# Group 6's copy ahead of the early weights, and the bias as three bf16 rows

## The chip, the cores and the metric

The kernel runs on one core of one Trainium2 chip. The metric is the device time of one execution in microseconds (us), the median of several runs.

## The reference

Four graph layers act in turn on x (4096 nodes, 128 features) with one adjacency matrix adj (4096 by 4096, zeros and ones). Each is followed by a residual sum and a layer norm over the features.

```
x = layernorm(x + L0(x, adj)); x = layernorm(x + L1(x, adj))
x = layernorm(x + L2(x, adj)); x = layernorm(x + L3(x, adj))

L0: lin = standardised(x @ W.T + b);  D^-1/2 (adj + I) D^-1/2 @ lin
L1: softmax over the neighbours of (adj * (x @ Hv)), times x
L2: weights from sensitivity(adj) where adj < 1;  weights @ (x @ W + B)
L3: h = relu(adj @ x @ gcn_w + gcn_b); layer norm over features, ln_g, ln_b
    then a Mamba block: xz = h @ w_in, a causal convolution of 4 taps, silu,
    dt/B/C from u @ w_xp, softplus(dt), a scan of 16 states over the 4096 nodes,
    y * silu(z), @ w_out
```

For an adjacency of zeros and ones the third layer adds nothing that its layer norm doesn't express by a rescaling of the variance, and the kernel folds it into the norm after layer two (L886). It checks that the matrix is of that kind and that the scores of the second layer have a small enough range; if not, it goes to a general path that doesn't run here. Layer one below is L0, layer two is L1, and the Mamba stage is L3.

## The kernel before, in words

**Load stage.** The adjacency streams in as 128 pieces of 128 by 1024. VectorE makes bf16 zeros and ones of them, TensorE transposes them and the result stays on chip as fp8 (`big`, seen as `at8`). Fp32 operands of the adjacency products are split into three bf16 parts (high, middle, low) that are added up in PSUM.

**Layer one.** The 4096 nodes form NC = 8 groups of 512. `acc(k)` is the PSUM bank with the product for group k. TensorE works through a list `entry(g, k, jb)`; when group k's product is complete it raises `f_mm`. ScalarE then copies the bank to SBUF (`turned_out(k)`, L599 to L605, raises `f_ev`), and TensorE transposes it back (`back(k)`, L480 to L486, raises `f_bk`). TensorE's order at the end is: group 6's last entries, back(5), the first four blocks of group 7 (12 matmuls), back(6), the other 84 of group 7's matmuls, then layer two's first group, and then back(7).

VectorE's `rows_in(k)` (L769) adds the rows to x and takes their mean and variance (`f_var`). GpSimd makes scale and bias of the norm from them (L393 to L398, `f_rstd`). ScalarE's `norm(k)` (L566) applies them, four instructions. VectorE's `score(k)` (L757) takes each node's score with Hv (`f_sc`). After group 4, VectorE and GpSimd find the range of the first 16 blocks' scores (L401, an all-reduce over the partitions, `f_all`), from which VectorE forms the shift of the softmax (L829, `f_sh`).

**The operand of layer two.** `weight(i)` (L607) is ScalarE's exponential of the scores for one of three sets of groups: 0 to 3, 4 and 5, 6 and 7. VectorE's `weight_columns(i)` (L795) puts the weights as three bf16 columns into z2, by way of `wr`. `weighted(g)` (L805) multiplies two groups of x with the weights, ScalarE's `parts(g)` (L614) casts the high and middle parts, VectorE's `rest_of(g)` (L812) forms the remainders, and its last step raises `e_z`, once per group.

TensorE's layer two (`neighbours`, L522) takes six row blocks group by group of z2, 24 matmuls per group, each group after its `e_z`. Then it takes the other 26 row blocks, 32 matmuls each.

Each engine runs its instructions in the order in which they are written; semaphores hold them across engines. ScalarE's order in the turn is: copies 0 to 5, each followed by the norm of the group before, then weight(0), copy 6, norm(5), parts(0), norm(6), parts(2), copy 7, weight(1) and so on (L621 to L636). VectorE's is: rows_in(0 to 5) with the scores of the group before, shift, rows_in(6), weight_columns(0), weighted(0), score(5), rest_of(0), weighted(2), rest_of(2), rows_in(7) and so on (L822 to L845).

**Mamba stage.** The nodes go through in 8 chunks k of 512, each with 16 turns, one for each state n. In a turn ScalarE makes the decay (L1776), GpSimd or VectorE the products with B and C (L1818, L1826, L1872), VectorE the scan (L1865), and TensorE adds the states' outputs up with an identity matmul (L1664). Between these, chunk k+1 is prepared step by step (`steps`, and PE_STEPS at L2050), and TensorE makes the adjacency products of chunk k+2 or k+3 (L907). ScalarE evicts such a product in front of the step "hT" (L1685, L1697); the scan's first turns of the next chunk stand behind that on ScalarE.

One step of the preparation is "h" on TensorE (L1605 to L1616): a matmul puts the bias gcn_b into all rows of the bank PB, and four products with gcn_w are added to it. ScalarE's relu L1690 reads the sum. For chunks k from 1 the step stands in turn 13 of the chunk before, or in the prologue ahead of the first turn for k = 1. `gbbc` holds gcn_b on all 128 partitions in fp32. `sel` holds on its partitions 0 to 95 three copies of a 32 by 32 identity, in bf16; `PB` and `osb` are a bank and a buffer of SBUF.

Of the kernel before, what the change touches and what calls it, by code (L numbers as in the profile page):

```python
# [7 lines left out]
ALU = mybir.AluOpType  # L8
# [3 lines left out]
BF16 = mybir.dt.bfloat16  # L12
# [4 lines left out]
P = 128  # L17
N = 4096
D = 128
T = N // P  # L20
# [42 lines left out]
def build(nc, x, adj, W0, b0, Hv, W2, B2, gcn_w, gcn_b, ln_g, ln_b, w_in, conv_w, conv_b, w_xp,  # L63
          w_dt, b_dt, A_log, D_skip, w_out, out):
    with ExitStack() as ctx:
        def sb(name, shape, dt=F32):
            return ctx.enter_context(nc.sbuf_tensor(name, shape, dt))
# [25 lines left out]
        w0T = sb("w0T", [P, P])  # L93
# [18 lines left out]
        ones_f = sb("ones_f", [1, P])  # L112
# [7 lines left out]
        srow = sb("srow", [P, T])  # L120
        norm0 = sb("norm0", [P, 2])
        shift = sb("shift", [P, 1])
        wr = sb("wr", [P, T])
        bcol = sb("bcol", [P, 1])
        near = sb("near", [1, 2])
        srange = sb("srange", [P, 4])
# [184 lines left out]
        def front():  # L311
            with nc.Block() as block:  # L312
# [239 lines left out]
                def _(act):  # L552
# [46 lines left out]
                    def turned_out(k):  # L599
                        act.wait_ge(f_mm, k + 1)  # L600
                        if k == 0:
                            act.wait_ge(q_rdy, NPIECES)
                        if k >= 2:
                            act.wait_ge(f_bk, k - 1)
                        nc.scalar.copy(ytmp[k % 2], acc(k)[:, :]).then_inc(f_ev, 1)  # L605
# [12 lines left out]
                                act.wait_ge(e_res, index(h))  # L618
                                nc.scalar.copy(z2[:, 4 * h:4 * h + 4, i * D:(i + 1) * D], v4(tmp(h)[i])).then_inc(e_hi, 1)

                    for k in range(6):  # L621
                        turned_out(k)
                        if k >= 1:
                            norm(k - 1)
                    weight(0)
                    turned_out(6)
                    norm(5)
                    parts(0)
                    norm(6)
                    parts(2)  # L630
# [20 lines left out]
                def _(dve):  # L651
# [176 lines left out]
                    dve.wait_ge(f_all, 1)  # L828
                    nc.vector.tensor_scalar(shift[:, 0:1], srange[:, 2:3], -1.0, None, ALU.mult).then_inc(f_sh, 1)  # L829
                    rows_in(6)  # L830
                    weight_columns(0)
                    weighted(0)
                    score(5)
                    rest_of(0)
                    weighted(2)
                    rest_of(2)
# [340 lines left out]
        def transposed(G, count, what):  # L1177
# [3 lines left out]
            with nc.Block() as block:  # L1181
# [28 lines left out]
                def _(pe):  # L1210
# [25 lines left out]
        names = ("ax_ps ax_sb h_ps h_rdy hvar hrstd hn hT_ps hT_sb xz_ps xz_sb conv_rdy carried u_rdy dbc_ps "  # L1236
                 "dtr_rdy bc_rdy dt_ps sp_abs sp_exp sp_ln dt_rdy dtu_rdy b_ps b_rdy c_ps cs_rdy dA_rdy dBu_rdy scanned kept "
                 "prod_v prod_p summed yz_rdy o_ps o_read ovar orstd o_rdy o_out osb_free A_rdy "
                 "cw_in wk_rdy stage_rdy bc_out sp_p sp_a zs_rdy hpow opow lnc_rdy").split()
        m = {n: sem("m_" + n) for n in names}  # L1240
        b_in = [sem(f"m_b_in{i}") for i in range(BUFS)]
        c_in = [sem(f"m_c_in{i}") for i in range(BUFS)]
# [284 lines left out]
        def fast_mamba(m):  # L1527
# [8 lines left out]
            osb = qf[:, 0:CH]  # L1536
# [66 lines left out]
            def pe_prep(pe, k, step):  # L1603
                o = own(k)
                if step == "h":  # L1605
                    pe.wait_ge(m["ax_sb"], k + 1)
                    if k:
                        pe.wait_ge(m["sp_abs"], 2 * NH * k)
                    if k >= 3:
                        pe.wait_ge(m["o_read"], k - 2)  # L1610
                    nc.tensor.matmul(PB[:, :], ones_f[0:1, :], gbbc[0:1, :].unsqueeze(1).broadcast_to([1, 4, P]),
                                     start=True, stop=False)
                    for q in range(4):
                        last = nc.tensor.matmul(PB[:, q * P:(q + 1) * P], axs[k % 2][:, q * P:(q + 1) * P], gw[:, :],  # L1614
                                                start=False, stop=(q == 3))
                    last.then_inc(m["h_ps"], 1)  # L1616
                elif step == "hT":
                    pe.wait_ge(m["hn"], k + 1)
                    for q in range(4):
                        last = nc.tensor.transpose(PB[:, q * P:(q + 1) * P], hbuf[:, q * P:(q + 1) * P], ident[:, :])  # L1620
                    last.then_inc(m["hT_ps"], 1)
                elif step in ("z0", "z1"):
                    i = int(step[1])
                    if i == 0:
                        pe.wait_ge(m["hT_sb"], k + 1)
                    else:
                        pe.wait_ge(m["xz_sb"], 3 * k + 1)
                    nc.tensor.matmul(PB[:, :], win[:, DI + i * P:DI + (i + 1) * P], hT, start=True, stop=True)\
                        .then_inc(m["xz_ps"], 1)
                elif step in ("x0", "x1"):  # L1630
                    i = int(step[1])
                    pe.wait_ge(m["xz_sb"], 3 * k + 2 + i)
                    for j in range(K):
                        last = nc.tensor.matmul(PB[:, :], wink[:, j, i * P:(i + 1) * P], h_all[:, j:j + CH],  # L1634
                                                start=(j == 0), stop=(j == K - 1))
                    last.then_inc(m["xz_ps"], 1)
                elif step == "dbc":
                    pe.wait_ge(m["u_rdy"], NH * k + NH)
                    for h in range(NH):
                        last = nc.tensor.matmul(PB[0:6 * S + R, :], wxp3[:, h, :], o["u"][h],  # L1640
                                                start=(h == 0), stop=(h == NH - 1))
                    last.then_inc(m["dbc_ps"], 1)
                else:
                    h = int(step[2])
                    if h == 0:
                        pe.wait_ge(m["stage_rdy"], k + 1)
                    else:
                        pe.wait_ge(m["sp_abs"], 2 * NH * k + 2)
                    nc.tensor.matmul(PB[:, :], wdt[:, h * P:(h + 1) * P], o["stage"][6 * S:6 * S + R, :],  # L1649
                                     start=True, stop=True).then_inc(m["dt_ps"], 1)  # L1650
# [243 lines left out]
            with nc.Block() as block:  # L1894
# [126 lines left out]
                @block.vector  # L2021
                def _(dve):
                    seq = Chain(dve, mam_seq)
                    nc.vector.memset(h_all[:, 0:K - 1], 0.0).then_inc(m["carried"], 1)
                    dve.wait_ge(m["cw_in"], 16)
                    for j in range(K):
                        nc.vector.tensor_tensor(wink[:, j, :], win[:, 0:DI], cw_all[:, :, j], ALU.mult)\
                            .then_inc(m["wk_rdy"], 1)
                    for step in ("stats", "a", "bc"):
                        dve_prep(dve, seq, 0, step)  # L2030
                    for k, step in [s for t in range(-4, 0) for s in steps(DVE_STEPS, t)]:
                        dve_prep(dve, seq, k, step)
                    for t in range(TN):
                        c, n = t // S, t % S
                        dve_scan(dve, t)
                        for k, step in steps(DVE_STEPS, t):
                            dve_prep(dve, seq, k, step)
                        if not is_pool(t):
                            dve_product(dve, t)
                        if n == 0 and c:  # L2040
                            dve_gate(dve, seq, c - 1)
                        if n == 12 and c:
                            dve_out(dve, seq, c - 1)
                    dve_gate(dve, seq, NC - 1)
                    dve_out(dve, seq, NC - 1)
# [62 lines left out]
```

## Time and profile before

| | us |
|---|---|
| timed runs, median of 3 | 1180.6 (1180.17 to 1182.0) |
| the profiled execution's own time | 1187.2 |
| its span | 1185.2 |
| TensorE (PE) busy | 1032.6, 87% |
| VectorE (DVE) busy | 822.2, 69% |
| ScalarE (ACT) busy | 589.9, 50% |
| GpSimd (POOL) busy | 555.1, 47% |

The span is cut at the first and last instruction of the profiled execution, and its own time is what a timer gave for the same execution. PEld is TensorE's loading of the stationary operand. A busy share is an average over stages with different limits. The load stage lasts to about 270 us, layer one's rest to 368, layer two to 538, and the Mamba stage begins at 557.

In a timeline, each line has the start, the duration, the engine, the source line, the operation and its operands; "[idle before <-releaser]" is how long the engine stood still in front of it and what ended that. A fp32 matmul has two records (x2), one for each pass.

### The profile page before, as it was taken

What the parts mean: (1) busy time and instruction counts of PE and PEld (TensorE: products, weight loads), DVE (VectorE), ACT (ScalarE), POOL (GpSimd) and SP (SyncE); (2) the same over time, 40 slices, a digit from 0 to 9 for tenths busy, and PEclk for the clock granted to TensorE, in tenths of its full rate; (3) what the DMA queues carried; (4) which work ended last, traced back from release to release, by engine and by line L of the source; (5) the groups of instructions that cost most, each with busy time, mean ns of one, the idle gap of its engine ahead of it and who ended that gap; (6) DMA issues with size and microseconds to landing.
All of it is one profiled execution on the core that took longest, in us unless ns stands there. A gap on an engine that the chain in (4) does not pass through costs nothing.

```text
span 1185.2 us, 14517 instructions
## 1 busy us (share of the span) xinstructions
PE 1032.6 (87%) x4822; PEld 521.9 (44%) x4822; DVE 822.2 (69%) x1402; ACT 589.9 (50%) x1206; POOL 555.1 (47%) x551
## 2 busy tenths in 40 slices
PE   4786789999979999999987889999999999687573
PEld 3454455554435555554433343434444343333231
DVE  4768889991176654442017678988978888898984
ACT  3557777880034111111155647666575766666541
POOL 0000000000031000000008889989898998999992
PEclk9676789999989999999997999999999999888887
DMA  8748888970000000000012333433433443444441
GB/s 277 236 143 281 286 287 287 320 243 1 1 1 10 1 1 1 1 1 19 1 47 97 120 114 124 145 116 127 121 139 116 139 135 111 131 142 149 134 128 34
DMA packets 64384, 141.18 MB, mean 119 GB/s; under 512 B 8745, under 2 KB 13617, under 8 KB 64305
## 3 DMA queue, kind: packets, MB, share of 16 engines
q1 hardware_dynamic: 64304, 140.22, 36.0%
q8 instruction: 39, 0.64, 0.2%
q14 instruction: 41, 0.33, 0.1%
HBM read 137.57 MB, written 2.62 MB: 118 GB/s over the span
## 4 chain that ended last, share of the span: by engine, by line
PE 25%; POOL 14%; issue 9%; DVE 2%; ACT 1%; POOLq 0%; ACTq 0%; DVEq 0%
PE bank L1664 10%; PE bank L907 9%; POOL z L1818 6%; POOL z L1826 3%; POOL big L1818 2%; PE bank L1634 2%; POOL big L1826 1%; PE bank L1649 1%; DVE bank L1865 1%; POOL big L1802 1%; PE bank L1640 1%; PE bank L1675 1%; DVE z L1872 1%; POOL mst L1792 1%; PE bank L1614 1%
## 5 line engine op out<-in xcount | busy, mean ns | idle before, releaser
L1818 POOL TENSOR_TENSOR z<-big 128x512 f32<-128x512 f32 x184 | 230.4, 1294 | 11.4 <-PE bank L1664 11.0
L1664 PE MATMUL bank<-z,ident 128*128 128x512 f32 x368 | 189.4, 648 | 40.2 <-DVE z L1872 34.4
L1776 ACT ACTIVATE bank<-big,alog 128x512 f32<-128x512 f32 x256 | 166.5, 685 | 40.1 <-DVE big L1854 24.1
L907 PE MATMUL bank<-big,z 128*128 128x512 fp8e4 x768 | 174.7, 381 | 1.0 <-PEq L312 1.0
L524 PE MATMUL bank<-z,big 128*128 128x388 bf16 x1024 | 169.5, 327 | 0.0
L475 PE MATMUL bank<-big,z 128*128 128x512 fp8e4 x672 | 163.8, 390 | 0.1
L579 ACT ACTIVATE z<-z 128x1024 f32<-128x1024 uint32 x128 | 134.7, 1054 | 41.1 <-DVE q_mem L660 40.9
L1865 DVE TENSOR_TENSOR_SCAN bank<-bank,state,z 128x512 f32<-128x512 f32 x94 | 116.8, 1282 | 42.7 <-POOL z L1818 17.7
L731 DVE CAST big<-bank 128x1024 fp8e4<-128x1024 bf16 x96 | 117.0, 1220 | 32.3 <-PE bank L499 31.0
L1664 PEld LDWEIGHTS bank<-z,ident 128*128 128x128 f32 x368 | 72.8, 204 | 135.1 <-issue 60.2
L524 PEld LDWEIGHTS bank<-z,big 128*128 128x128 fp8e4 x1024 | 99.1, 97 | 69.9
L499 PE MATMUL bank<-ident_bf,q_mem 128*128 128x128 bf16 x1024 | 92.3, 244 | 39.5 <-DVE q_mem L660 39.1
L907 PEld LDWEIGHTS bank<-big,z 128*128 128x128 bf16 x768 | 74.4, 98 | 100.5 <-issue 21.3
L1865 DVE TENSOR_TENSOR_SCAN z<-bank,state,z 128x512 f32<-128x512 f32 x90 | 110.6, 1269 | 11.4 <-issue 5.2
L1826 POOL TENSOR_TENSOR z<-z,big 128x512 f32<-128x512 f32 x90 | 113.6, 1298 | 9.2 <-ACT state L1758 9.1
L389 POOL TENSOR_TENSOR dinv<-deg,neg_half 128x4 f32<-128x4 f32 x8 | 10.8, 1344 | 217.1 <-DVE deg L696 217.1
L499 PEld LDWEIGHTS bank<-ident_bf,q_mem 128*128 128x128 bf16 x1024 | 75.4, 110 | 74.0 <-DVE q_mem L660 57.4
L475 PEld LDWEIGHTS bank<-big,z 128*128 128x128 bf16 x672 | 64.6, 100 | 65.8 <-issue 6.1
L1818 POOL TENSOR_TENSOR big<-big 128x512 f32<-128x512 f32 x72 | 90.6, 1298 | 0.2
L660 DVE TENSOR_SCALAR q_mem<-z 128x1024 bf16<-128x1024 f32 x128 | 85.4, 683 | 3.4 <-PE bank L499 2.5
L1664 PE MATMUL bank<-big,ident 128*128 128x512 f32 x144 | 73.9, 641 | 15.8 <-DVE big L1872 15.8
L409 POOL TENSOR_TENSOR st_b<-miss,neg_half 128x4 f32<-128x4 f32 x8 | 8.1, 1015 | 141.0 <-DVE miss L886 141.0
(210 smaller groups left out, 1280.5 us busy)
## 6 DMA issues: line engine op xcount, KB each, us to landing
z<-in_adj_dram SPq DMA_DIRECT2D x128, 512.0 KB, 4.8
big<-bc_rows SPq DMA_DIRECT2D x256, 256.0 KB, 3.4
out_dram<-q_mem SPq DMA_DIRECT2D x8, 256.0 KB, 2.5
z<-in_L_gnn_conv_w_dram SPq DMA_DIRECT2D x1, 512.0 KB, 3.7
bc_rows<-big SPq DMA_DIRECT2D x8, 64.0 KB, 3.0
win<-in_L_gnn_w_in_dram SPq DMA_DIRECT2D x1, 256.0 KB, 2.6
wout<-in_L_gnn_w_out_dram SPq DMA_DIRECT2D x1, 128.0 KB
big<-in_L_gnn_W_dram SPq DMA_DIRECT2D x1, 64.0 KB, 1.8
```

The source lines that it names most:

```text
L475: last = nc.tensor.matmul(acc(k)[:, :], z, at8[:, 4 * k:4 * k + 4, jb, :], start=(jb == 0 and part == 0), stop=(jb == T - 1 and part == 2))
L499: last = nc.tensor.transpose(bank[p % 2][:, :].bitcast(BF16)[:, b * P:(b + 1) * P], q01[:, p % 2, b * P:(b + 1) * P], ident_bf[:, :])
L524: last = nc.tensor.matmul(row_bank(r)[:, 0:ZW], at8[:, r, jb, :], z2[:, jb, 0:ZW], start=(jb == 0), stop=(jb == T - 1))
L579: nc.scalar.activation(a, a.bitcast(U32), ACT.Copy, scale=2.0 ** -23, accum_out=miss[:, p:p + 1]).then_inc(bits_sum, 1)
L660: nc.vector.tensor_scalar(q01[:, p % 2, :], a, 1.0, None, ALU.is_equal).then_inc(q_rdy, 1)
L731: nc.vector.tensor_copy(big[:, p * PW:(p + 1) * PW], bank[p % 2][:, :].bitcast(BF16), saturate=False)\
L907: last = nc.tensor.matmul(l3_bank(k)[:, :], z1[:, jb, part * D:(part + 1) * D], at8[:, 4 * k:4 * k + 4, jb, :], start=(i == 0), stop=(i == ...
L1664: nc.tensor.matmul(Y[h][:, :], ident[:, :], w_pairs[pair(t)][h], start=first_of_chunk(t), stop=last_of_chunk(t)).then_inc(m["summed"], 1)
L1776: nc.scalar.activation(decay(t, h)[:, :], own(c)["dt"][h], ACT.Exp, scale=Aneg[:, h, n:n + 1])\
L1818: nc.gpsimd.tensor_tensor(w_pairs[pair(t)][h], own(c)["dtu"][h], bs[t % BUFS], ALU.mult)\
L1826: nc.gpsimd.tensor_tensor(w, w, cs_[s % BUFS], ALU.mult).then_inc(m["prod_p"], 1)
L1865: nc.vector.tensor_tensor_scan(w if is_pool(t) else dA, dA, w, state[:, h, n:n + 1], ALU.mult, ALU.add)\
```

## The change

Four edits.

1. ScalarE: copy 6 and norm(5) now stand before weight(0), in the loop with the others.
2. VectorE: score(5) stands in front of weight_columns(0) instead of behind weighted(0).
3. `wr` is no buffer of its own any more but a part of w0T, and bias3 is another part, 96 partitions by 128 elements in bf16.
4. The bias of step "h" enters TensorE as one bf16 matmul over 96 rows. At the start of the Mamba stage VectorE splits gcn_b into three bf16 parts, in partitions 0 to 31, 32 to 63 and 64 to 95 of bias3. The stationary operand is the first column of sel, repeated 128 times with step 0; it is 1 in partitions 0, 32 and 64, so the three parts are added. In chunk 0 TensorE waits for `bias_rdy` in front of it.

```
-        wr = sb("wr", [P, T])
+        wr = w0T[:, D // 2:D // 2 + T]
+        bias3 = w0T[0:96, 0:D // 2].bitcast(BF16)
...
-                    for k in range(6):
+                    for k in range(7):
                         turned_out(k)
                         if k >= 1:
                             norm(k - 1)
                     weight(0)
-                    turned_out(6)
-                    norm(5)
                     parts(0)
...
                     rows_in(6)
+                    score(5)
                     weight_columns(0)
                     weighted(0)
-                    score(5)
                     rest_of(0)
...
-                    nc.tensor.matmul(PB[:, :], ones_f[0:1, :], gbbc[0:1, :].unsqueeze(1).broadcast_to([1, 4, P]),
-                                     start=True, stop=False)
+                    if k == 0:
+                        pe.wait_ge(m["bias_rdy"], 1)
+                    nc.tensor.matmul(PB[:, :], sel[:, 0:1].broadcast_to([96, P]),
+                                     bias3[:, :].unsqueeze(1).broadcast_to([96, 4, P]), start=True, stop=False)
...
                     nc.vector.memset(h_all[:, 0:K - 1], 0.0).then_inc(m["carried"], 1)
+                    left = osb[0:96, 0:P]
+                    seq(nc.vector.tensor_copy(bias3[:, :], gbbc[0:96, :]))
+                    seq(nc.vector.tensor_tensor(left, gbbc[0:96, :], bias3[:, :], ALU.subtract))
+                    seq(nc.vector.tensor_copy(bias3[32:64, :], left[32:64, :]))
+                    seq(nc.vector.tensor_copy(bias3[64:96, :], left[64:96, :]))
+                    seq(nc.vector.tensor_tensor(left[64:96, :], left[64:96, :], bias3[64:96, :], ALU.subtract))
+                    nc.vector.tensor_copy(bias3[64:96, :], left[64:96, :]).then_inc(m["bias_rdy"], 1)
                     dve.wait_ge(m["cw_in"], 16)
```

## Rows read from the trace of the kernel before

**Rows 1.** Windows: stretch, length, busy PE, PEld, DVE, ACT, POOL, granted clock, DMA.
```profile
330.00:341.50 11.50, 9.67 (x48) 4.63 (x48) 10.71 (x59) 5.61 (x14) 4.98 (x12) 1.00 0.01 3
...
347.40:350.80 3.40, 3.40 (x10) 1.73 (x11) 2.21 (x11) 0.00 (x0) 0.00 (x0) 0.50 0.00 0
```

**Rows 2.** Timeline of TensorE from 335 to 420 us.
```profile
338.76 2.75 PE L475 MATMUL bank<-big,z 128*128 128x512 fp8e4 x12
347.37 1.12 PE L484 MATMUL bank<-ident,z 128*128 128x128 f32 x4 [5.86 <-ACT z L605]
348.28 16.99 PE L475 MATMUL bank<-big,z 128*128 128x512 fp8e4 x72
...
368.37 4.12 PE L524 MATMUL bank<-z,big 128*128 128x388 bf16 x24
372.33 0.60 PE L484 MATMUL bank<-ident,z 128*128 128x128 f32 x4
```

**Rows 3.** Timeline of ScalarE from 335 to 400 us.
```profile
340.12 1.65 ACT L569 ACTIVATE xs<-xs,miss,st_b 128x128 f32<-128x128 f32 x4 [1.91 <-POOL miss L398]
346.54 0.31 ACT L612 ACTIVATE st_a<-srow,shift 128x16 f32<-128x16 f32 x1 [4.77 <-DVE shift L829]
346.75 0.57 ACT L605 COPY z<-bank 128x512 f32<-128x512 f32 x1
355.32 1.65 ACT L569 ACTIVATE xs<-xs,miss,st_b 128x128 f32<-128x128 f32 x4 [8.00 <-POOL miss L398]
356.87 0.60 ACT L619 CAST z<-z 128x512 bf16<-128x512 f32 x1
```

**Rows 4.** Timeline of GpSimd from 335 to 400 us.
```profile
345.87 0.37 POOL L401 PARTITION_ALL_REDUCE srange<-srange  x1 [5.79 <-issue]
353.41 0.29 POOL L393 TENSOR_TENSOR st_a<-miss,lnc 128x4 f32<-128x4 f32 x1 [7.17 <-issue]
...
355.08 0.20 POOL L398 TENSOR_TENSOR miss<-miss,st_b 128x4 f32<-128x4 f32 x1
```

**Rows 5.** Waits of GpSimd from 783 to 852 us: total, times, longest.
```profile
POOL z L1826 <- ACT state L1758: 3.6, 1, 3.6
```

**Rows 6.** Chain of waits from 755 to 858 us: start, duration, what.
```profile
756.20 1.05 PE bank L1611 x2
...
824.77 1.05 PE bank L1611 x2
...
826.91 2.59 PE bank L907 x12
829.50 1.72 PE bank L1664 x4
```

**Rows 7.** Chain of waits from 1000 to 1060 us.
```profile
1026.18 2.45 POOL z L1818 x2
```

**Rows 8.** Timeline of VectorE from 335 to 400 us.
```profile
351.29 0.07 DVE L799 MEMSET z<- 128x16 bf16 x1
...
352.35 0.69 DVE L809 TENSOR_TENSOR z<-xs,st_a 128x512 f32<-128x512 f32 x1
...
357.33 0.08 DVE L761 DVE_READ_ACCUMULATOR2_ANT srow<- 128x1 f32 x1
357.58 0.69 DVE L815 TENSOR_TENSOR z<-z 128x512 f32<-128x512 f32 x1 [0.17 <-ACT z L619]
...
358.95 0.69 DVE L819 TENSOR_TENSOR z<-z 128x512 bf16<-128x512 f32 x1
...
381.94 1.29 DVE L819 TENSOR_TENSOR z<-z 128x512 bf16<-128x512 f32 x2
```

**Rows 9.** Page, costliest groups: source line, engine, form, count, busy us, mean ns, idle.
```profile
L907 PEld LDWEIGHTS bank<-big,z 128*128 128x128 bf16 x768 | 74.4, 98 | 100.5 <-issue 21.3
```

**Rows 10.** Timeline of TensorE from 536 to 636 us.
```profile
628.39 1.11 PE L1620 MATMUL bank<-ident,z 128*128 128x128 f32 x4 [9.36 <-ACT z L1694]
```

**Rows 11.** Timeline of VectorE from 536 to 636 us.
```profile
561.34 2.20 DVE L2027 TENSOR_TENSOR z<-win,z 128x256 f32<-128x256 f32 x4 [3.81 <-DMA z<-in_L_gnn_conv_w_dram]
```

More of the change, by code:

```diff
@@ L1238, in build @@
                  "prod_v prod_p summed yz_rdy o_ps o_read ovar orstd o_rdy o_out osb_free A_rdy "
-                 "cw_in wk_rdy stage_rdy bc_out sp_p sp_a zs_rdy hpow opow lnc_rdy").split()
+                 "cw_in wk_rdy stage_rdy bc_out sp_p sp_a zs_rdy bias_rdy hpow opow lnc_rdy").split()
         m = {n: sem("m_" + n) for n in names}
```

## The prediction, made before the changed kernel was run

> **What bounds the kernel now.** I read the busy shares by slice first, then the windows of the turn from layer one to layer two, then each engine's rows there, then the chain of waits and the idle time in the Mamba stage.
>
> In the turn from layer one to layer two TensorE sets the end. It runs at full clock until 341.5 us, stands still until 347.4, and then works at half clock until 350.8 [rows 1]. The stop of 5.86 us stands before the transposes of group 6 (L484), which wait for ScalarE's copy L605 [rows 2]. From 348.28 on TensorE has no idle time: layer one's rest, then layer two's L524 from 368.37. The rows of layer two follow it, so whatever is gained at the start of L524 moves everything up to the Mamba stage.
>
> ScalarE could have copied group 6 much earlier. It finished its normalisation of group 4 at 341.77 and then stood in front of weight(0) until 346.54, because the shift comes from GpSimd's all-reduce [rows 3, 4]. The copy was queued behind it. Group 6's product was complete before 338.8, where TensorE goes on with (7,7,0 to 3) [rows 2].
>
> GpSimd has a fixed course here: the all-reduce starts 5.79 us after its last operation, and the next operation, on group 5, another 7.17 us after that; group 5's scale is there at 355.28 [rows 4]. Nothing in the change moves GpSimd's part.
>
> In the Mamba stage TensorE and GpSimd share the path. In each chunk from 715 to 983 GpSimd waits once, 3.6 us, for a state that follows on TensorE's end of the next adjacency product [rows 5]; the chain between two such points is TensorE without a break, with both passes of L1611 on it [rows 6]. Near 1028 the chain is GpSimd's [rows 7].
>
> **Part one, the copy of group 6 in front of the early weights.** Nothing is added; the order changes on ScalarE (copy 6, norm 5, then weight 0) and on VectorE (score 5 ahead of weight_columns 0).
>
> Copy 6 starts behind norm(4), as ScalarE's L619 began 1.55 us after the start of the norm ahead of it (355.32, 356.87 [rows 3]): 340.12 + 1.55 = 341.67. TensorE's transposes follow a copy's start by 0.62 (347.37 - 346.75), so at 342.3 instead of 347.4: 5.1 us. TensorE's idle time shrinks from 5.86 to about 0.8, which is 5.86 less those 5.1. In 330 to 341.5 TensorE was busy for 9.67 of 11.5 us, so it had 1.8 us of such gaps, and was granted 1.00 throughout; from 347.4 to 350.8, behind the long stop, it was granted 0.50 [rows 1]. So the half clock should go too: those 3.4 us hold the work of 1.7. TensorE would reach layer two at 368.4 - 5.1 - 1.7 = 361.6.
>
> What is late next is z2, the operand of layer two. ScalarE now does norm(5) at 355.32 and weight(0) only behind it, at 356.87 [rows 3] instead of 346.54. VectorE ends score(5) at 357.41 and starts weight_columns at 357.5 [rows 8]. The columns took 1.06 us (351.29 to 352.35), the products 0.61 each, so the products start at 358.56 and 359.17. ScalarE's first copy follows at 359.3, VectorE's difference 0.71 behind at 360.0, ScalarE's second at 360.7, VectorE's last at 361.37 (the paces between 356.87 and 358.95 [rows 3, 8]). e_z 1 falls at about 362.05. TensorE waits 0.5 us and does group 0 of L524 in 3.97 (24 at 0.165 [rows 2]), up to 366.05.
>
> The next thing late is the copy of group 7. ScalarE stands in order: after parts(0) at 361.9, norm(6) takes 1.65, to 363.4; parts(2) and its second half behind VectorE's difference end at 366.0; copy 7 starts there, and TensorE's last transposes at 366.65 instead of 372.33 [rows 2]. That is 5.7 us, and this is the term I use, not the 6.8 of TensorE's own stretch. Behind it all is as before, moved: in the old trace the group that needs weight(1) has its z2 (e_z 5) at 382.6 [rows 8], 10.3 behind these transposes; TensorE needs it 12.4 behind them (0.44, then three groups of 3.97). Cover 2.1 us. VectorE is free at 366.8, before it is wanted for rows_in(7) at 367.3.
>
> If ScalarE's chain were a microsecond slower, one microsecond of the 5.7 goes. Ends of the term: 4.4 (each of the two new waits 0.6 us longer) and 6.8 (no new wait at all).
>
> The rule that speaks against it: short idle times between groups of matmuls, in a kernel that cycles through PSUM banks, make the clock swing between its two levels (the Trainium skill, TensorE: Matmul & The Clock Gate, A second HAM failure mode: psum-queue depth-cycling). By that rule the 1.7 us come back behind the idle at 342, and part one gives 4.5 (rival E); by the rows of 330 to 341.5 it gives 5.7.
>
> **Part two, the bias.** L1611 was one fp32 matmul per chunk in two passes, 1 row by 512 columns: 1.05 us until L1614 [rows 6]. Two such passes with a full stationary operand take 0.86 (L1664, 1.72 for four), so 0.19 is a weight load that isn't covered. The new one is a single bf16 pass, 96 rows. No matmul of before has its form. Lower bound: L907, 12 in 2.59, 0.216 each [rows 6]; L524 gives the same per column for a bf16 moving operand (0.165 for 388 [rows 2]). Upper bound: 1.05, no gain, if an incomplete stationary operand with step 0 is dear. I take 0.216 plus one uncovered bf16 load of 0.1 [rows 9], 0.32: it is nearest to L907, and the 1 row matmul shows the uncovered load. Gain 0.73 each, between 0 and 1.0 (0.216, and the 0.19 of the next load covered too).
>
> The Trainium skill (TensorE: Matmul & The Clock Gate, Back-to-back issue gap) gives about 131 ns per N=512 matmul in a stream with loads. By it the bias is 0.23 and the gain 0.82 each, 0.5 us more in sum; the 0.216 of these rows speaks against it.
>
> Which of the eight count: chunk 0 (565.4; its row is as those of rows 6), where TensorE has no idle time from 557.5 to 619 and the later preparations wait for it; chunks 2 to 6 (683.5, 756.2, 824.8, near 893 and 962), on the chain. Chunk 1's at 616.8 doesn't: TensorE waits 9.36 us behind it [rows 10]. Chunk 7's, near 1028, lies where GpSimd holds the chain [rows 7]. Six by 0.73 is 4.4 us. GpSimd's wait in chunks 3 to 6 falls from 3.6 to 2.9 and doesn't become the bound [rows 5].
>
> The six small VectorE operations start at the Mamba stage's start, 557.5, and by the nearest row (128x512 in 0.69; these have a quarter of the elements) take at most 0.35 each, 2.1 together. VectorE waits for a DMA until 561.34 [rows 11], and TensorE's new wait is at 565.4: cover 1.7 us and 5.8 us. Behind the waiting matmul on TensorE stand L1614 and all later products; ScalarE's L1690 waits for those. Without cover they would cost up to 2.1 us once. I count nothing. The move of wr into w0T changes no time.
>
> **Sum.** 5.7 + 4.4 = 10.1 us. The profiled execution took 1187.2 us for a span of 1185.2, so it should come to 1177.1. The three timed runs have their median at 1180.6, 6.6 below; the same difference gives 1170.5.
>
> **Rivals.**
> Bias not cheaper (A): the 96 row matmul costs about what two passes did. For it: uncovered loads at incomplete operands; against: L907's 0.216. Only part one: 1174.9.
> The turn gives little (B): ScalarE's and VectorE's new order makes z2 later by some 4 us more than computed. For it: weight(0) moves from 346.54 to 356.9 and the whole preparation of z2 hangs behind it; against: each step's pace is in rows 3 and 8. Part one 1.5, sum 5.9: 1174.7. If both A and B hold, 1179.
> More than computed (C): no new waits (6.8) and the bias at 0.216 with the load of L1614 covered too (1.0 each, six times): 12.8 in sum, 1167.8.
> Clock (E): the short idle times left in the turn cost the clock again. TensorE runs 3.4 us at 0.50 behind the gap at 342, arrives at 363.3 and is 1.2 behind z2. For it: the half clock stood behind the stop of 5.86; against: 1.00 in the stretch with gaps up to 0.8 [rows 1]. Part one 4.5, sum 8.9: 1171.7, inside the forecast's own range. The rule of the Trainium skill named in part one is this case.
> Slower (D): group 5's scale now stands in front of the whole of z2, where it had stood in front of its second half. Were GpSimd to stand still once more between the all-reduce and that scale, for as long as both of its idle times (5.79 + 7.17 = 12.96), all of it would reach TensorE: 12.96 - 10.1 = +2.9, 1183.5. It decides from 10.1 us on, that is, group 5's scale after 365.4 instead of 355.28. For it: the two idle times are the largest unexplained ones here [rows 4]; against: the timed runs agree within 1.8 us, and GpSimd's sequence is unchanged.
>
> **How the numbers follow.** Forecast 0.64, A 0.10, B 0.10 (both together 0.03 of these), C 0.07, E 0.05, D 0.04. The forecast's own range is 1168.5 to 1172.5. With C's beginning and with A and B the range is 1167.5 to 1175.5; left out are parts of C, the combination and D. A measurement of this kernel can tell 0.2%, 2.4 us, from nothing. Faster than that 0.91, within 0.05, slower 0.04.
>
> **What would show it.** Before group 6's L484 an idle time of 0.8 instead of 5.86, and 1.00 granted at 348; L401 and L393 at their old times; L612 at about 356.9; the first L524 at 362.1 with a short wait in front, the last L484 of the turn at 366.7; layer two's end 5.7 earlier. L1611's line as one pass of some 0.3 us; the chunk period 67.8 instead of 68.56. Wrong it would be if L524 waited 2 us or more, if a clock of 0.5 came behind 342, or if the chunk period stayed.

## The result and the profile after

| | before | changed kernel |
|---|---|---|
| timed runs, first set, median | 1180.38 (4 runs, 1176.12 to 1182.0) | 1164.8 (4 runs, 1161.59 to 1167.1) |
| ratio, 95% interval | | 0.9869 [0.9842, 0.9896] |
| second set | 1180.37 (22 runs) | 1166.4, ratio 0.9891 [0.987, 0.9913] |
| third set | 1179.83 (11 runs) | 1161.54, ratio 0.9855 [0.9829, 0.9881] |
| the profiled execution, and its span | 1187.2, 1185.2 | 1163.6, 1161.7 |

It is faster, by 15.6 us in the first set and 14.0 and 18.3 in the others. The forecast was 1170.5, 10.1 us less, with a range from 1167.5.

The timeline of TensorE in the turn, changed kernel (start, duration, what; in brackets the idle time in front and its releaser). Source lines are one or two off from before: L485 is L484, L525 is L524, L606 is L605.

```profile
330.86 0.66 PE L485 MATMUL bank<-ident,z 128*128 128x128 f32 x4 [0.78 <-ACT z L606]
331.36 2.75 PE L476 MATMUL bank<-big,z 128*128 128x512 fp8e4 x12
334.89 0.66 PE L485 MATMUL bank<-ident,z 128*128 128x128 f32 x4 [0.78 <-ACT z L606]
335.38 15.70 PE L476 MATMUL bank<-big,z 128*128 128x512 fp8e4 x72
...
354.28 4.12 PE L525 MATMUL bank<-z,big 128*128 128x388 bf16 x24
358.63 0.66 PE L485 MATMUL bank<-ident,z 128*128 128x128 f32 x4 [0.23 <-ACT z L606]
```

The stop of 5.86 us in front of group 6's transposes [rows 2] is 0.78, the 72 matmuls behind it take 15.70 instead of 16.99, and the half clock of [rows 1] is gone. The place behind group 6's transposes lies at 335.4 us here, in the first of these windows of the changed kernel (length, busy time of PE, PEld, DVE, ACT, POOL, granted clock, DMA):

```profile
330.00:341.50 11.50, 9.95 (x50) 4.87 (x50) 8.62 (x49) 2.92 (x7) 2.03 (x5) 1.00 0.01 1
341.50:347.40 5.90, 5.90 (x29) 2.67 (x28) 0.00 (x0) 0.00 (x0) 1.64 (x5) 1.00 0.00 0
347.40:350.80 3.40, 3.40 (x18) 1.56 (x16) 2.22 (x14) 1.85 (x5) 1.60 (x4) 1.00 0.00 0
```

The absolute times don't line up with before: group 5's transposes, the first line above, lie at 330.86 us and lay at 338.27. What lies in front of them, the load stage and the first part of layer one, is called the load stage from here on. Over the 17 traces of this study it ended between 326.5 and 341.9 us; the 7 with the old place of `wr` have a mean of 331.7, the 10 with the new one 332.2. So stages are compared by their lengths.

ScalarE in the same stretch, timeline, beside [rows 3]:

```profile
347.40 1.65 ACT L570 ACTIVATE xs<-xs,miss,st_b 128x128 f32<-128x128 f32 x4 [12.57 <-POOL miss L399]
348.95 0.29 ACT L613 ACTIVATE st_a<-srow,shift 128x16 f32<-128x16 f32 x1
351.41 0.62 ACT L620 CAST z<-z 128x512 bf16<-128x512 f32 x1 [2.16 <-DVE z L808]
...
358.00 0.58 ACT L606 COPY z<-bank 128x512 f32<-128x512 f32 x1
```

And GpSimd, beside [rows 4]:

```profile
338.33 0.37 POOL L402 PARTITION_ALL_REDUCE srange<-srange  x1 [5.64 <-issue]
345.60 0.19 POOL L394 TENSOR_TENSOR st_a<-miss,lnc 128x4 f32<-128x4 f32 x1 [6.90 <-issue]
...
347.17 0.20 POOL L399 TENSOR_TENSOR miss<-miss,st_b 128x4 f32<-128x4 f32 x1
```

As forecast, weight(0) (L613) stands behind norm(5) now, and the operand of layer two hangs behind both. From the end of group 5's scale to the last transposes it is 358.63 - 347.37 = 11.3 us; the prediction had 11.4 (366.65 - 355.28). GpSimd's two stops were 0.4 us shorter in this execution.

The four traces of the changed kernel show what the turn hangs on. The last transposes started 11.25 or 11.26 us behind group 5's scale in each, and GpSimd's second stop (6.90, 7.07, 7.39 and 7.73 us) puts the turns in order: 27.77, 27.86, 28.16 and 28.53. With the first stop added, each turn is 15.2 us longer than the two stops. The longest stop and the wait in front of layer two that goes with it, timelines of GpSimd and TensorE in after_4, a later trace of the changed kernel:

```profile
346.47 0.19 POOL L394 TENSOR_TENSOR st_a<-miss,lnc 128x4 f32<-128x4 f32 x1 [7.73 <-issue]
355.14 4.12 PE L525 MATMUL bank<-z,big 128*128 128x388 bf16 x24 [0.71 <-DVE z L818]
```

The bias in the Mamba stage, chain of waits, changed kernel, beside [rows 6]:

```profile
804.82 0.22 PE bank L1612
805.04 0.89 PE bank L1615 x8
805.93 2.59 PE bank L906 x12
```

Before, the bias took 1.05 us and the products with gcn_w behind it 1.09. Now it is 0.22 and 0.89: 1.03 us less, where 0.73 was forecast. GpSimd's wait per chunk in the middle chunks [rows 5] fell from 3.6 to

```profile
POOL z L1827 <- ACT state L1759: 2.6, 1, 2.6
```

and the chunk period from 68.56 to 67.50 us.

**Where the time went, by stage.** Lengths in us, each read as the difference of two starts in a trace; means of four traces of before and four of the changed kernel, with the extremes where they differ by more than 0.3.

| stage | before | changed | less by |
|---|---|---|---|
| group 5's transposes to the last ones of layer one | 34.18 (33.8 to 34.9) | 28.08 (27.8 to 28.5) | 6.1 |
| to the Mamba stage | 185.17 | 185.24 | -0.1 |
| Mamba prologue, to GpSimd's first product (L1802) | 62.32 | 61.30 | 1.0 |
| to chunk 2's bias | 63.34 (62.5 to 63.7) | 62.92 (62.0 to 63.6) | 0.4 |
| to chunk 3's bias | 72.28 (71.1 to 72.7) | 71.31 (70.0 to 71.8) | 1.0 |
| to chunk 6's bias | 205.64 | 202.49 | 3.2 |
| to the end | 224.10 (223.4 to 224.8) | 221.48 (220.6 to 222.4) | 2.6 |
| sum | 847.0 | 832.8 | 14.2 |

The bias is in four of these stages: once in the prologue, once up to chunk 3, three times up to chunk 6, once in the last, 6.2 in all. The turn's 6.1 and the bias's 6.2 leave 1.9 us, and they sit at the start and at the end of the Mamba stage. The 1.03 us can be read in the prologue and from chunk 3's bias to chunk 6's; in the stage before and in the last one the scatter between executions is as large as one bias.

### The profile page after: what moved, and what is told of

It reads as the page before. It is cut to its first block, busy times and chain, and to the rows that moved or that the text cites. A ratio compares the mean times of both kernels' runs of the same rounds, so it can differ in the third digit from the quotient of the medians.

```text
span 1161.7 us, 14508 instructions
## 1 busy us (share of the span) xinstructions
PE 1014.3 (87%) x4814; PEld 515.2 (44%) x4814; DVE 823.6 (71%) x1408; ACT 589.8 (51%) x1206; POOL 554.5 (48%) x551
## 4 chain that ended last, share of the span: by engine, by line
PE 23%; POOL 17%; issue 10%; DVE 2%; ACT 1%; POOLq 0%; ACTq 0%; DVEq 0%
PE bank L906 9%; PE bank L1665 9%; POOL z L1819 7%; POOL z L1827 4%; POOL big L1819 3%; POOL big L1827 2%; PE bank L1635 1%; PE bank L1676 1%; PE bank L1650 1%; POOL big L1803 1%; PE bank L1641 1%; DVE bank L1866 1%; POOL mst L1793 1%; PE bank L1615 0%; DVE z L1873 0%
## 5 line engine op out<-in xcount | busy, mean ns | idle before, releaser
L525 PE MATMUL bank<-z,big 128*128 128x388 bf16 x1024 | 169.5, 327 | 0.0
L525 PEld LDWEIGHTS bank<-z,big 128*128 128x128 fp8e4 x1024 | 99.0, 97 | 70.0 <-issue 0.2
L1866 DVE TENSOR_TENSOR_SCAN z<-bank,state,z 128x512 f32<-128x512 f32 x90 | 110.5, 1269 | 10.3 <-issue 5.1
L390 POOL TENSOR_TENSOR dinv<-deg,neg_half 128x4 f32<-128x4 f32 x8 | 10.7, 1342 | 210.0 <-DVE deg L695 210.0
```

Of the source, the lines that this page charges most:

```text
L525: last = nc.tensor.matmul(row_bank(r)[:, 0:ZW], at8[:, r, jb, :], z2[:, jb, 0:ZW], start=(jb == 0), stop=(jb == T - 1))
L1866: nc.vector.tensor_tensor_scan(w if is_pool(t) else dA, dA, w, state[:, h, n:n + 1], ALU.mult, ALU.add)\
```

## The experiments

**The same two kernels again.** No edit.

> The kernel before, unchanged, for a second profile. Theory S (sizes): the turn gave 6.3 us and the bias 1.03 us in each of six chunks, 12.5 in all; what the profiles differ by beyond that (7.4 us in the load stage, 3.3 us of half clock in the first chunks of the Mamba stage) is scatter between executions. By S this kernel's ratio to before is 1.000 within 0.2%, and its load stage and its clock dips lie elsewhere than in the first profile: group 5's transposes back (L484) come at another time than 338.27 by some us. Rival T (clock): the dips at 656 and 702 us belong to the old kernel's rhythm and return at the same places, 1.7 and 1.6 us each.

Measured: 1180.0, ratio 0.9995 [0.997, 1.002]. Group 5's transposes came at 327.32 us instead of 338.27, and the load stage of this trace was shorter than that of three of the changed kernel's four traces. So the 7.4 us by which the first two traces differ there are no effect of the change. Of T's two places one came back and one didn't: the granted clock was 0.69 from 645.5 to 651.0 us, which is the place of 656 in the first trace, and 1.00 from 691.4 to 696.0, the place of 702, where it had been 0.63.

> The changed kernel, unchanged, for a second profile and a firmer ratio. S: 12.5 us less than before, ratio 0.9894; T: 12.5 plus 3.3, ratio 0.9866, and again no half clock between 605 and 700 us. Rival L (layout): dropping the buffer wr moved what lies behind it and shortens the load stage, so that group 5's transposes come near 331 us again; S has them anywhere between 328 and 340.

Measured: 1166.4, ratio 0.9891 [0.987, 0.9913], group 5's transposes at 327.00. L has fallen: old and new layout give the same load stages (327.3 and 327.0 in this pair). S's 12.5 us lie in the interval, T's 15.8 just outside; the third set, 0.9855, has it the other way round. T's second part fell: between 682.8 and 687.0 us this trace has a granted clock of 0.59.

**The turn alone**, as a diff against before.

```
-                    for k in range(6):
+                    for k in range(7):
                         turned_out(k)
...
-                    turned_out(6)
-                    norm(5)
...
+                    score(5)
                     weight_columns(0)
                     weighted(0)
-                    score(5)
```

> Only the new order in the turn (ScalarE's copy 6 and norm 5 ahead of weight 0, VectorE's score 5 ahead of the weight columns); wr and the fp32 bias as before. S: 6.3 us less, 1174, ratio 0.9947, and from group 5's transposes back to the last ones of the turn 27.8 us instead of 34.1. T: the same, with the half clock in the first Mamba chunks still there. L: the same 6.3, no gain in the load stage.

Measured: 1169.96, ratio 0.9913 [0.989, 0.9937], 10.3 us. The turn took 27.77 us, as forecast here, 6.4 less than before's mean. But the kernel gained more than the 6.3 us of S, and the lower end of the interval (7.4) is above it.

**The bias alone**, with wr inside w0T and the turn as before.

```
-                    nc.tensor.matmul(PB[:, :], ones_f[0:1, :], gbbc[0:1, :].unsqueeze(1).broadcast_to([1, 4, P]),
-                                     start=True, stop=False)
+                    nc.tensor.matmul(PB[:, :], sel[:, 0:1].broadcast_to([96, P]),
+                                     bias3[:, :].unsqueeze(1).broadcast_to([96, 4, P]), start=True, stop=False)
```

> Only the bias as three bf16 rows, with wr inside w0T; the turn's order as before. S: 6 chunks x 1.03 = 6.2 us less, 1174, ratio 0.9948. T: 6.2 + 3.3 = 9.5 less, ratio 0.992, if the shorter bias is what keeps the clock up. L: 6.2 and several us more out of the load stage. The forecast's own term (0.73 each) would be 4.4.

Measured: 1169.32, ratio 0.9923 [0.99, 0.9945], 9.1 us. Chunks 3 to 6 take 202.57 us (before 205.64) and the prologue 61.30 (62.32), 1.03 per bias. S's 6.2 us lie just outside the interval (6.5 to 11.8 us), T's 9.5 in it; L fell, as group 5's transposes came at 331.13. The turn has its stop again, as its timeline of TensorE shows:

```profile
340.05 1.11 PE L485 MATMUL bank<-ident,z 128*128 128x128 f32 x4 [5.67 <-ACT z L606]
```

The two parts alone give 10.3 and 9.1 by the times, together 19.4, where the whole gives 14 to 18. The intervals are wide enough (7.4 to 13.0, 6.5 to 11.8, and 10.3 to 20.2 over the three sets of the whole) for the parts to add up all the same. Behind the load stage the traces have 9.7 us for the turn alone (mean of three), 10.7 for the bias alone (one trace) and 14.2 for the whole (mean of four). That points to something in each part that isn't added up when they come together, but it isn't shown.

**What of the turn is the copy, and what the weights.** This and all diffs below are against the changed kernel. The copy alone moved, weight(0) stays ahead of norm(5), VectorE's order as before:

```
-                    for k in range(7):
+                    for k in range(6):
                         turned_out(k)
                         if k >= 1:
                             norm(k - 1)
+                    turned_out(6)
                     weight(0)
+                    norm(5)
```

> As the changed kernel, ScalarE's copy of group 6 behind norm 4, but weight(0) ahead of norm 5 and VectorE's order as before: the copy alone moves. S: 0.78 before group 6 stays, the two small waits go (0.3): turn 27.5. My prediction's step, by which the late weights cost 1.1 us in the turn (6.8 against 5.7), has it at 1.1 less than the changed kernel, 26.7. R: 27.8 or more.

Measured: 1164.19, ratio 0.9879 [0.9843, 0.9916]. The turn took 27.27 us; no wait before layer two or the last transposes. S had 27.5, my prediction's step 26.7. The late weights of the changed kernel thus cost 0.5 to 1.3 us against this trace (27.8 to 28.5 in the four), 0.8 on average, of the 1.1 that the prediction gave them. GpSimd's second stop was long in this trace, 7.53 us, and the turn was short even so: only with the late weights does that stop reach TensorE.

And the copy ahead of norm(4):

```
-                    for k in range(7):
+                    for k in range(6):
                         turned_out(k)
+                        if k == 5:
+                            turned_out(6)
                         if k >= 1:
                             norm(k - 1)
                     weight(0)
+                    norm(5)
```

> The changed kernel, but ScalarE copies group 6 right behind group 5's copy, ahead of norm 4; weight(0) stays ahead of norm 5, and VectorE keeps its old order. Theory S (the turn is TensorE's own work plus its waits): the changed kernel waits 0.78 before group 6's transposes, about 0.1 before layer two and 0.23 before the last transposes, 1.1 in all; without them the turn from group 5's transposes to the last ones is 26.7 us instead of 27.8, and the kernel 1.1 us below the changed one, 0.9 thousandths, which the times can hardly tell but the trace can. Rival R (the gain hangs on the weights' order): an early weight(0) pushes norm 5 and group 7's chain back, and the turn is no shorter than 27.8.

Measured: 1162.9, ratio 0.9854 [0.9832, 0.9876]; turn 26.28. TensorE has no idle time before group 6's transposes, in the timeline of this kernel:

```profile
341.89 0.66 PE L485 MATMUL bank<-ident,z 128*128 128x128 f32 x4 [0.78 <-ACT z L606]
342.38 2.75 PE L476 MATMUL bank<-big,z 128*128 128x512 fp8e4 x12
344.97 0.60 PE L485 MATMUL bank<-ident,z 128*128 128x128 f32 x4
```

R has fallen with both: an early weight(0) does no harm. The expectation of 26.7 was a little too long. Run once more beside the changed kernel on one chip:

> The changed kernel beside copy_early_b on one chip. S: ratio 0.989 to 0.990 (12.4 us plus up to 1.9 of clock), turn 27.8 to 28.2, last additions 3.70 or 5.4 by chance.

> ScalarE's copy of group 6 right behind group 5's, weights early, bias as three bf16 rows, again. S: turn 26.3, 1.6 us less than the changed kernel, ratio 0.9015 thousandths lower at about 0.988; if its 0.9854 of the first time comes again and the changed kernel stays at 0.989, something more than the turn is in it.

Measured: the changed kernel 1161.54, ratio 0.9855 [0.9829, 0.9881], turn 28.53; this one 1164.55, ratio 0.9859 [0.9835, 0.9884], turn 26.28. The expectation for the changed kernel missed twice: its interval lies below 0.989, and its turn is above 28.2. In the turn the early copy is 1.8 us better than the mean of the changed kernel's four traces, and 2.3 better than the trace beside it. By the times the two can't be told apart: side by side the changed kernel has the lower median and the ratios overlap nearly whole. The early copy is not shown to beat the changed kernel.

**What made the old bias dear.** The fp32 bias over all 128 rows:

```
-                    nc.tensor.matmul(PB[:, :], sel[:, 0:1].broadcast_to([96, P]),
-                                     bias3[:, :].unsqueeze(1).broadcast_to([96, 4, P]), start=True, stop=False)
+                    nc.tensor.matmul(PB[:, :], ident[:, 0:1].broadcast_to([P, P]),
+                                     gbbc[:, :].unsqueeze(1).broadcast_to([P, 4, P]), start=True, stop=False)
```

> The changed kernel with the bias as one fp32 matmul of two passes again, but over all 128 rows: stationary operand the first column of the fp32 identity repeated, moving operand gbbc. It measures what of L1611's price was its type and what its single row. Theory M1 (rows): a one row stationary operand left both its own load (0.19) and the next one (0.20) uncovered; with 128 rows bias and products take 0.86 + 0.89 = 1.75 us instead of 2.14 before and 1.11 in the changed kernel; chunk period 68.2. M2 (type): the loads are uncovered because the operand is fp32, and it takes 2.14, period 68.55.

Measured: timeline of TensorE in this kernel,

```profile
735.25 1.02 PE L1612 MATMUL bank<-gbbc,ident 128*128 128x512 f32 x2
736.11 1.05 PE L1615 MATMUL bank<-gw,big 128*128 128x128 f32 x8
737.00 2.75 PE L906 MATMUL bank<-big,z 128*128 128x512 fp8e4 x12
```

From start to start 0.86 and 0.89, together 1.75; three chunks take 204.36 us, 68.1 each. M1 holds, M2 falls. 1171.26, ratio 0.9936 [0.9916, 0.9955].

The bf16 bias over one row:

```
+                    nc.tensor.matmul(PB[:, :], sel[0:1, 0:1].broadcast_to([1, P]),
+                                     bias3[0:1, :].unsqueeze(1).broadcast_to([1, 4, P]), start=True, stop=False)
```

> The changed kernel with only the first of the three bf16 rows (the middle and low parts of the bias are left out): one bf16 pass over one row. M1 (rows): 0.22 + 0.10 for its own load, then 0.89 + 0.20, together 1.41 us from the bias to the next adjacency product instead of 1.11; chunk period 67.8. M2 (type): 1.11 and 67.5, as with 96 rows.

Measured: chain of waits,

```profile
741.59 0.32 PE bank L1612
741.91 1.09 PE bank L1615 x8
```

1.41 us together, and 67.8 per chunk: M1 again. So of the 1.03 us, 0.64 is the second pass (0.86 against 0.22), and 0.39 is the two weight loads that a one row operand leaves uncovered in front and behind. The load itself shows it, in the timelines of PEld, first the changed kernel with 96 rows, then this one:

```profile
804.23 0.10 PEld L1612 LDWEIGHTS bank<-w0T,sel 96*128 96x128 bf16 x1 [0.24 <-issue]
741.52 0.09 PEld L1612 LDWEIGHTS bank<-w0T,sel 1*128 1x128 bf16 x1 [0.76 <-issue]
```

The record of the matmul that belongs to it starts at 804.66 in the first, 0.43 us behind the load's start, and at 741.52 in the second, together with it. How many rows are needed was not measured between 1 and 96. This kernel took 1167.61 us, ratio 0.9896 [0.9864, 0.9927].

**The 1.9 us that are left.**

> The kernel before, a third profile. Behind the load stage the traces of before take 846.9 and 846.5 us, those of the changed kernel 830.8 and 832.7: 14.9 between the means, of which the turn (6.5) and six biases (6.2) explain 12.7. Open are 2.2 us, which sit in the first Mamba chunks and behind chunk 6's bias step (223.4 and 224.8 against 222.1 and 220.8, of which 1.0 is a bias). S: scatter of the clock between executions; a third trace has from chunk 6's bias step to the end anything between 221 and 225, and behind the load stage 844 to 847. T: the old kernel has a slower end of its own; 223.4 or more again.

> The kernel before, a fourth profile, for the same question. S: at least one of the new traces of before has less than 222.5 us from chunk 6's bias step to the end. T: 223.4 or more in all.

> The changed kernel, a third profile. S: turn 27.8 to 28.2, chunk period 67.5, and from chunk 6's bias step to the end anything between 220 and 224. T: less than 222.4.

Measured, from chunk 6's bias to the end: before_3 224.63, before_4 223.58, after_3 222.42; turn of after_3 27.86. All four traces of before are at 223.4 or more, as T had it; S had room for both new ones at first, but before_3's 847.8 us behind the load stage are outside S's 847, and the second bound, one trace below 222.5, fell. The changed kernel's third trace lies in S's range and misses T's bound of 222.4 by 0.02. The turn alone has before's instructions in the Mamba stage, so it was profiled twice more:

> The turn's new order alone, a second profile. In the Mamba stage its instructions are those of the kernel before. At the end of the program TensorE did the last three additions in 5.4 to 5.7 us in all four traces of before, and in 3.70 in the one of this kernel. S (chance of the clock): of this profile and the next at least one shows 5.4 or more at that place, or 3.2 or more for the last product. P (the turn's new order shifts the rhythm of the clock): 3.70 and 2.05 in both.

> The same kernel, a third profile, for the same question. S: from chunk 6's bias step to the end 221 to 225, not the same in the three. P: 221.7 again.

Measured: 221.43 and 222.30 (221.72 in the first), last additions 3.70 and 4.39, last product 2.05 in both. S of part1_b has fallen; P misses one of its four numbers there, the 4.39. For the whole stage the three values lie within 0.9 us of each other and also in S's range of 221 to 225, so part1_c decides nothing. The last stretch in the timeline of TensorE, first in before_3, which is the kernel before:

```profile
1157.16 5.40 PE L1664 MATMUL bank<-z,ident 128*128 128x512 f32 x8 [2.14 <-DVE z L1872]
1164.66 3.66 PE L1675 MATMUL bank<-wout,big 128*128 128x128 f32 x16 [2.11 <-DVE big L1882]
```

Then in part1_b, the turn alone:

```profile
1146.51 3.70 PE L1662 MATMUL bank<-z,ident 128*128 128x512 f32 x8 [2.14 <-DVE z L1870]
1152.32 2.05 PE L1673 MATMUL bank<-wout,big 128*128 128x128 f32 x16 [2.11 <-DVE big L1880]
```

The same instructions with the same idle times in front (2.14 and 2.11), 5.40 against 3.70 and 3.66 against 2.05. The windows over this end have a granted clock (third number from the right) of 0.72 in before_3:

```profile
1157.00:1169.00 12.00, 9.05 (x24) 5.36 (x24) 4.14 (x7) 0.32 (x2) 0.58 (x1) 0.72 0.02 5
```

and of 1.00 in part1_b:

```profile
1142.00:1155.00 13.00, 7.74 (x28) 3.97 (x28) 8.02 (x11) 2.18 (x8) 4.94 (x5) 1.00 0.07 20
```

And ahead of chunk 3, timeline of TensorE in before_3:

```profile
697.40 1.12 PE L1620 MATMUL bank<-ident,z 128*128 128x128 f32 x4 [2.32 <-ACT z L1694]
698.31 3.90 PE L907 MATMUL bank<-big,z 128*128 128x512 fp8e4 x12
```

and in part1_b:

```profile
688.42 0.66 PE L1618 MATMUL bank<-ident,z 128*128 128x128 f32 x4 [2.32 <-ACT z L1692]
688.92 2.75 PE L905 MATMUL bank<-big,z 128*128 128x512 fp8e4 x12
```

After an idle time of 2.32 us in both, TensorE went on at half clock in the first and at full clock in the second (granted 0.65 from 697.4 to 702.0 and 1.00 from 688.4 to 693.0), 1.6 us apart. But this needs no change of the kernel. The same place in before_again, which is the kernel before as well:

```profile
691.45 0.66 PE L1620 MATMUL bank<-ident,z 128*128 128x128 f32 x4 [2.34 <-ACT z L1694]
```

Here TensorE went on at full clock behind 2.34 us. The stage to chunk 3 took 72.6 to 72.7 us in three of before's four traces, 71.1 in the fourth and 71.1 in all three of the turn alone; the changed kernel, which has the same turn, took 71.7 to 71.8 in three of its four and 70.0 in one, that is 72.7 to 72.8 and 71.1 with the bias's 1.03 put back.

That falls of TensorE's clock of this size make these stages longer or shorter is shown. That the change moves them is likely for the last stage only: three traces of the turn alone are 3.6 us below before in the stages beyond the turn, the changed kernel 1.9, and the bias alone 4.2 in its one trace, and in the last stage the turn alone (221.4 to 222.3) and before (223.4 to 224.8) don't overlap. The other traces are mixed. With each one's measured bias gain taken off, copy_mid is 4.2 us below before, copy_early 3.0 and 1.9, the fp32 bias over 128 rows 2.8, and the bf16 bias over one row 0.7 above it, with 5.40 us for the last additions as in before. In the last stage 11 of the 13 traces of all kernels other than before, the bias gain put back, lie below all four of before, and two (after_3 and the bf16 bias over one row) among them. Why a turn or a bias should do this isn't shown, and stays open; scatter between executions isn't excluded.

## Why the prediction was wrong

Its direction was right and its size too small: 10.1 us against 14.2 in the traces and 14.0 to 18.3 in the times. Two steps failed. The bias was priced at a gain of 0.73 us and gave 1.03, 1.8 us over six chunks; and the other stages' times were taken as fixed, a term of nothing without a reason, where the Mamba stage gave 1.9 us more through TensorE's clock. By its own steps:

- **The turn, 5.7 forecast, 6.1 measured.** The copy's step was right: idle 0.8 (0.78), full clock behind it, L613 late, the last transposes held by ScalarE's chain. GpSimd's stops were shorter by 0.4 in the first trace, and the wait in front of the last transposes was 0.23 instead of 0.6. With the prediction's own stops of 12.96 us the relation of the four traces (a turn of 15.2 us more than both stops) gives 28.2, 5.9 us below the first trace of before, so the term was right to 0.2. In the changed kernel the weights' late place takes back 0.8 us of what the copy alone gives.
- **The bias, 0.73 forecast, 1.03 measured, six times: 1.8 us.** This step failed by size, with its mechanism half right. I priced the 96 row operand like the one row operand, with one uncovered load of 0.1 in front and the next one's 0.2 behind. The bf16 bias over one row measured just that, 0.32 and 1.09. With 96 rows both loads are covered, as with 128. The prediction had named this as rival C, 1.0 each, and gave it 0.07.
- **The six biases on the path:** the prologue and the three chunks from 3 on show 1.02 to 1.05 each. Those of chunks 2 and 6 stand in stages where the clock scatters by more than that, so for them the stages don't show it by themselves. That GpSimd doesn't become the bound is right as well (2.6 us of wait left).
- **The cost of the six VectorE operations at nothing** is borne out: the prologue is 1.0 shorter, which is the bias's whole gain.
- **The clock in the Mamba stage, 1.9 us**, was in no term. I took the stages' other times as fixed, and the half clock stretches there come and go, between two executions of the kernel before too. How much of the 1.9 us is the change's is open.
- **The rivals.** A fell with the 0.22; B with the turn's 28.1 us; E, and the rule of the Trainium skill behind it (TensorE: Matmul & The Clock Gate, A second HAM failure mode: psum-queue depth-cycling), with 1.00 granted from 330 to 350.8 behind gaps of 0.78: here the trace doesn't agree with the rule. In the Mamba stage gaps of 2.1 to 2.3 us had either clock behind them, so there it agrees in part. D's third stop didn't come, and both stops together took 12.5 to 13.3 us in the changed kernel's four traces, against 12.3 to 13.0 before. But D's path is real: a longer stop reaches TensorE in full, 0.8 us between the shortest turn and the longest.
- **The range** ended at 1167.5, drawn from C's beginning. Turn and bias as measured make 12.3 us, 1168.1, inside it. The first set is 15.6 us lower, 3.3 more than that: 1.9 of these are the clock's in the traces, and 1.4 are placed by no trace. The load stage, which scatters by 15 us, may hold them. With turn and bias sized right the forecast would have been 1168.1 and still 3.3 us off; the missing term is what took the result out of the range.

## What to carry to other kernels

A wait for a slow engine (here GpSimd's all-reduce) should stand behind every short step that doesn't need it: one copy of 0.6 us, moved in front of it, made the turn 6.9 us shorter where it alone was moved, 1.7 of it as clock. What is moved behind such a wait along with it inherits the wait's scatter, as the late weights did here. A matmul that only adds a row is priced by its passes and by its rows: here it cost 0.22 us in bf16 over 96 rows, and in fp32 over one row 1.05 and 0.2 more in the next load. In this kernel TensorE's clock moved single stages by 1 to 2 us between executions, and a range should have room for that on the fast side too.

## What was not expected of the hardware

- A stationary operand of one row left two weight loads uncovered: 0.10 in front and 0.20 behind in bf16, 0.19 and 0.20 in fp32. One of 96 rows left none, although its columns are one column read with step 0.
- The load stage ended anywhere between 326.5 and 341.9 us after the start in 17 traces, without regard to the kernel. The clock granted between 50 and 100 us puts them in order: 0.84 in the trace that ended at 326.5, 0.77 in those from 327.0 to 331.3, 0.70 in those from 333.1 to 338.7, and 0.62 in the one at 341.9. What sets it isn't shown.
- About the same idle time was followed by half clock in one execution and by full clock in another of the very same kernel (2.32 and 2.34 us, before_3 and before_again).
- With the late weights, GpSimd's stop behind the all-reduce (6.90 to 7.73 us) reached TensorE in full: the turn was 15.21 to 15.23 us longer than GpSimd's two stops together in all four traces of the changed kernel.
